# Softmax sums from a column of ones, a bias product of 128 rows and written order tables in a Flamingo layer

**Profile.** How to read it: one execution, slowest core, us unless ns; L and a number is a source line. 1 busy time by engine, 2 the same in 40 slices (tenths; PEclk the granted TensorE clock), 3 DMA queues, 4 the chain that set the end, 5 groups by cost and what they waited for, 6 DMA issues and landing times.

```text
span 283.9 us, 4499 instructions; the slowest of 8 cores (278.5 to 283.9 us)
## 1 busy us (share of the span) xinstructions
PE 268.3 (94%) x1471; PEld 223.8 (79%) x1471; DVE 193.0 (68%) x505; ACT 131.4 (46%) x268; POOL 195.1 (69%) x188
## 2 busy tenths in 40 slices
PE   7948999897999999999999999999999999999975
PEld 6737778676888888888888888888888888889964
DVE  3556999997979898896856577565572554546732
ACT  2453775783978587434443544343362222122310
POOL 7118779979869978898899698979789222122310
PEclk9995999999999999999999999999999999999999
DMA  6698255173742423034564135534120000010112
GB/s 134 180 247 256 73 188 150 54 215 99 197 150 74 121 76 119 1 111 141 150 186 148 42 104 140 160 75 99 53 70 0 0 2 0 0 39 37 40 74 111
DMA packets 16399, 29.23 MB, mean 103 GB/s; under 512 B 7339, under 2 KB 7595, under 8 KB 16376
## 3 DMA queue, kind: packets, MB, share of 16 engines
q1 hardware_dynamic: 16000, 28.93, 34.8%
q10 hardware_dynamic: 376, 0.01, 0.1%
HBM read 25.75 MB, written 3.18 MB: 102 GB/s over the span
## 4 chain that ended last, share of the span: by engine, by line
PE 75%; DVE 12%; DMA 8%; SPq 1%; issue 1%; POOL 1%; DVEq 0%; POOLq 0%
PE gu L1063 14%; PE gu L1065 14%; PE gu L1064 14%; PE down L1087 7%; PE down L1089 7%; PE down L1088 7%; PE tr L998 6%; DMA w_rows<-w_by_rows 3%; DMA x<-x 3%; PE att L1045 2%; DMA w_spread<-spread 2%; PE att L1032 2%; DVE w_scales L844 2%; DVE columns L870 2%; DVE columns L905 1%
## 5 line engine op out<-in xcount | busy, mean ns | idle before, releaser
L1063 PE MATMUL gu<-wgu_hi,xT_hi 128*128 128x512 f32 (+1 forms) x192 | 73.8, 384 | 0.1
L1065 PE MATMUL gu<-wgu_hi,xT_lo 128*128 128x512 f32 (+1 forms) x192 | 71.7, 373 | 0.0
L1064 PE MATMUL gu<-wgu_lo,xT_hi 128*128 128x512 f32 (+1 forms) x192 | 71.4, 372 | 0.0
L676 POOL TENSOR_TENSOR h<-h,scales 128x512 f32<-128x512 f32 (+2 forms) x27 | 24.4, 903 | 38.5 <-DVE scales L853 38.4
L823 ACT ACTIVATE h<-gu 128x256 f32<-128x256 f32 (+1 forms) x48 | 17.4, 366 | 62.7 <-PE gu L1065 48.0
L960 DVE TENSOR_TENSOR h<-gu,h 128x256 f32<-128x256 f32 (+1 forms) x48 | 18.7, 392 | 38.7 <-ACT h L823 38.5
L1065 PEld LDWEIGHTS gu<-wgu_hi,xT_lo 128*128 128x128 f32 x192 | 36.1, 188 | 6.6
L714 POOL TENSOR_TENSOR w_in<-codes,w_spread 128x1024 f32<-128x1024 f16 (+1 forms) x18 | 40.1, 2230 | 1.4 <-DVE codes L860 1.3
L1063 PEld LDWEIGHTS gu<-wgu_hi,xT_hi 128*128 128x128 f32 x192 | 36.4, 189 | 6.0 <-issue 0.2
L1064 PEld LDWEIGHTS gu<-wgu_lo,xT_hi 128*128 128x128 f32 x192 | 36.2, 189 | 5.8
L709 POOL TENSOR_TENSOR w_in<-w_in,w_spread 128x1024 f32<-128x1024 f32 (+1 forms) x18 | 34.4, 1915 | 8.9 <-DMA w_spread<-spread 8.8
(11 more groups left out here) (88 smaller groups left out, 480.2 us busy)
## 6 DMA issues: line engine op xcount, KB each, us to landing
w_rows<-w_by_rows SPq DMA_DIRECT2D x15, 512.0 KB, 4.3
w_in<-w_by_chunks SPq DMA_DIRECT2D x15, 512.0 KB, 4.3
w_spread<-spread SPq DMA_DIRECT2D x6, 512.0 KB, 5.3
w_spread<-spread SPq DMA_DIRECT2D x10, 256.0 KB, 3.7
x<-x SPq DMA_DIRECT2D x8, 256.0 KB, 5.0
out<-x SPq DMA_DIRECT2D x8, 256.0 KB, 2.0
spread<-w_scales SPq DMA_DIRECT2D x30, 32.0 KB
w_rows<-w_by_rows SPq DMA_DIRECT2D x3, 256.0 KB, 2.7
```

What stands on the lines that cost most here:

```text
L676: pool.tensor_tensor(blocks(buf), blocks(src[:, 0:n]), of_blocks(of[:, 0:n // BLOCK]), ALU.mult).then_inc(done, 1)
L1063: pe.matmul(dst, xT_hi[:, t, k, :], hi, start=(k == 0), stop=False)
L1064: pe.matmul(dst, xT_hi[:, t, k, :], lo, start=False, stop=False)
L1065: last = pe.matmul(dst, xT_lo[:, t, k, :], hi, start=False, stop=(k == KD - 1))
```

**Starting point.**

- Median time, 3 runs: 287.55 us (286.29 to 287.95)
- Profiled execution: 286.06 us
- Span of its slowest core: 283.9 us (cores: 278.5 to 283.9)
- PE, DVE, ACT, POOL busy: 268.3 (94%), 193.0 (68%), 131.4 (46%), 195.1 us (69%)
- Chain that ended last, by engine: PE 75%, DVE 12%, DMA 8%
- PE in 40 slices, busy tenths: 7948999897999999999999999999999999999975
- DVE in 40 slices: 3556999997979898896856577565572554546732
- POOL in 40 slices: 7118779979869978898899698979789222122310
- Granted PE clock in 40 slices: 9995999999999999999999999999999999999999

**Computes.**

```python
def _L0_xattn_ref(memory, query, seq_mask, b):        # 8 heads of 64; 77 keys
    Q = _split_heads(query, H) * depth ** (-0.5)
    k_mem, v_mem = jnp.split(memory, 2, axis=2)
    logits = jnp.einsum('bhqd,bhkd->bhqk', Q, K) + b[0]
    logits = logits + -1e+30 * (1.0 - mask)
    weights = jax.nn.softmax(logits, axis=-1)
    out = jnp.einsum('bhqk,bhkd->bhqd', weights, V)
...
def _L0_ffn_ref(x, w_gate, w_up, w_down):             # 512 -> 1408 -> 512
    gate = fp4_linear(x, w_gate)                      # both operands to a 4-bit grid, blocks of 16
    y = fp4_linear(x, w_up)
    h = jax.nn.silu(gate) * y
    return fp4_linear(h, w_down)
x = x + jnp.tanh(g_xattn[0]) * _L0_xattn_ref(ctx_2048, _layernorm(x, axis=-1), mask_BxS2_ik0, L0_xattn_b)
x = x + jnp.tanh(g_ffn[0]) * _L0_ffn_ref(_layernorm(x, axis=-1), L0_ffn_w_gate, L0_ffn_w_up, L0_ffn_w_down)
```

**Change tried.**

1. The exponentials go straight into sp and are transposed undivided. The values get a 65th column for each head, which is one where the slice's row is a key of that head and zero elsewhere; so the value product also makes the sums. Y then takes reciprocals of them, multiplies and adds. The stage RS is gone. GpSimd makes the ones in a stage O of one memset and two affine_selects for each of the three slices.
2. bias_rows and ones span 128 partitions in place of 33.
3. The search functions are gone; five tables, one for each engine's stages, stand in the file. Entries W in TensorE's table are keep_warm products: 129 in all, beside the 36 of the start that stay.

```diff
-def make_order(tiles):
...
-def kept_warm(order, tiles):
...
+def steps(table):
+
+    return [(step.rstrip("0123456789"), int(step[len(step.rstrip("0123456789")):])) for step in table.split()]
...
+VECTOR_STEPS = """
+LN0 B0 WS0 LN1 SM0 SM1 LN2 WS1 Y0 Y1 SM2 Z0 LN3 SM3 WQ0 WS2 Y2 Y3 SM4 XS0 Z1 SM5 LN4 WQ1 Y4 WS3 SM6 Y5 LN5
...
+GPSIMD_STEPS = """
+LP0 O0 LP1 LP2 WU0 XP0 LP3 WG0 WU1 WL0 XP1 XU0 LP4 WG1 WU2 LP5 XP2 XU1 XG0 WG2 WU3 XG1 LP6 WL1 WG3 WL2 WL3
...
+TENSOR_STEPS = """
+QT0 W5 SC0 W1 SC1 W8 PT0 W2 QT1 W13 PT1 PV0 W1 PV1 W2 SC2 W2 SC3 W4 PT2 QT2 W8 PV2 PT3 W4 PV3 W2 SC4 W2
...
-        bias_rows = idle_hi[0:REST + 1, 0:HALF_KEYS].rearrange("p (h k) -> p h k", k=KEYS)
-        ones = idle_hi[0:REST + 1, D:D + P]
+
+        bias_rows = idle_hi[:, 0:HALF_KEYS].rearrange("p (h k) -> p h k", k=KEYS)
+        ones = idle_hi[:, D:D + P]
...
+                if stage == "O":
+                    sums = v[:].rearrange("p j (e d) -> p j e d", d=DH + 1)[:, :, :, DH]
+                    pool.memset(sums, 1.0).then_inc(v_summing, 1)
+                    for s, heads in enumerate(SLICE_HEADS):
...
                 elif stage == "EX":
                     act.wait_ge(maxima_made, n + 1)
+                    if n >= 2:
+                        act.wait_ge(turn_filled, TURN["PT", n - 2] + 1)
                     for hd in range(HALF):
-                        logits = att[:, n % 2, hd * KEYS:(hd + 1) * KEYS]
-                        top = HALF * (n % 2) + hd
-                        act.activation(logits, logits, ACT.Exp, bias=negmax[:, top:top + 1]).then_inc(exp_made, 1)
+                        keys, top = slice(hd * KEYS, (hd + 1) * KEYS), HALF * (n % 2) + hd
+                        act.activation(sp[:, n % 2, keys], att[:, n % 2, keys], ACT.Exp, bias=negmax[:, top:top + 1]
+                                       ).then_inc(exp_made, 1)
...
-                elif stage == "RS":
-                    heads = slice(HALF * (n % 2), HALF * (n % 2 + 1))
-                    powers = of_keys(att[:, n % 2, 0:HALF_KEYS])
-                    dve.wait_ge(exp_made, HALF * (n + 1))
-                    dve.tensor_reduce(rowsum[:, heads], powers, AX.X, ALU.add).then_inc(rs_made, 1)
-                    dve.wait_ge(rs_made, 2 * n + 1)
-                    dve.reciprocal(rs[:, heads], rowsum[:, heads]).then_inc(rs_made, 1)
-                    dve.wait_ge(rs_made, 2 * n + 2)
-                    if n >= 2:
-                        dve.wait_ge(turn_filled, TURN["PT", n - 2] + 1)
-                    dve.tensor_tensor(of_keys(sp[:, n % 2, 0:HALF_KEYS]), powers, for_keys(rs[:, heads]), ALU.mult
-                                      ).then_inc(p_made, 1)
                 elif stage == "Y":
                     t, j = divmod(n, 2)
                     half = x1[:, t, HALF_COLS * j:HALF_COLS * (j + 1)]
+                    values, factors = of_values(att[:, j, 0:HALF_COLS + HALF]), rs[:, HALF * j:HALF * (j + 1)]
                     dve.wait_ge(pv_ps, n + 1)
-                    dve.tensor_tensor(half, att[:, j, 0:HALF_COLS], half, ALU.add).then_inc(x1_made, 1)
+                    dve.reciprocal(factors, values[:, :, DH]).then_inc(rs_made, 1)
+                    dve.wait_ge(rs_made, 2 * n + 1)
+                    dve.tensor_tensor(values[:, :, 0:DH], values[:, :, 0:DH],
+                                      factors[:, :, None].broadcast_to([P, HALF, DH]), ALU.mult).then_inc(rs_made, 1)
+                    dve.wait_ge(rs_made, 2 * n + 2)
+                    by_heads = half.rearrange("p (h d) -> p h d", d=DH)
+                    dve.tensor_tensor(by_heads, values[:, :, 0:DH], by_heads, ALU.add).then_inc(x1_made, 1)
...
                 elif stage == "PT":
-                    pe.wait_ge(p_made, n + 1)
+                    pe.wait_ge(exp_made, HALF * (n + 1))
...
-                        col = VALUE_COL[s] + (head - SLICE_HEADS[s][0]) * DH
-                        last = pe.matmul(att[:, n % 2, head * DH:(head + heads) * DH], spT[:, n % 2, s, :],
-                                         v[:, n % 2, col:col + heads * DH], start=(s == 0), stop=(s == SLICES - 1))
+                        col, width = VALUE_COL[s] + (head - SLICE_HEADS[s][0]) * (DH + 1), heads * (DH + 1)
+                        start = head * (DH + 1)
+                        last = pe.matmul(att[:, n % 2, start:start + width], spT[:, n % 2, s, :],
+                                         v[:, n % 2, col:col + width], start=(s == 0), stop=(s == SLICES - 1))
```

More of the change, by code:

```diff
@@ L60 @@
 SPLIT = {20, 21, 22}
-PACES, LATENCY, PATIENCE = (900, 2200, 5900, 4900, 200), 280, 100
-URGENT = {'W': -18600, 'G': -10900, 'D': 25100, 'B': -18600, 'S': 2000, 'Z': -11300, 'X': 2900, 'H': 15000, 'A': -77200, 'E': 35200, 'Q': -1400, 'L': 11300, 'Y': 10500, 'P': 32300}
 CODE_ROW, CODE_GAP, TOP_ROW, TOP_GAP = 32, 2, 4, 1
-ISSUE, FIRST_ISSUES = 550, 4200
-ARRIVAL = {"XD": 2300, "V": 2500, "WA": 2700, "WD": 3000, "WB": 2200, "WE": 2700}
 def gapped_size(n, row, gap):
@@ L168, in hT_slots @@
     return slot, after
[L171 to L280, removed]
@@ L284 @@
-TURN_READ = {"QT": "QC", "PT": "PC", "XT": "XL", "HT": "HL"}
-TABLE, TABLE_LOAD = {"EX": "exp", "SI": "silu"}, 1290
-KEEP, KEEP_NS, KEEP_MOST, KEEP_COLS = 0.7, 110, 24, 256
-def make_order(tiles):
[L300 to L342, removed]
-        order.append((start, len(order), s))
-        ready.remove(s)
-        for f in followers[s]:
-            missing[f] -= 1
-            if not missing[f]:
-                ready.append(f)
-    assert len(order) == len(stages)
-    return [s for _, _, s in sorted(order)]
@@ L353, in kept_warm @@
-def kept_warm(order, tiles):
-    stages = stages_of(tiles)
-    free, end, counts = {"SP": FIRST_ISSUES, "PE": 6000}, {}, {}
-    for s in order:
-        engine, ns, before = stages[s]
-        start = max([free.get(engine, 0)] + [end[b] + (LATENCY if stages[b][0] != engine else 60) for b in before])
-        if s[0] == "DN":
-            break
-        if engine == "PE":
-            counts[s] = min(int(KEEP * (start - free["PE"]) / KEEP_NS), KEEP_MOST)
-        free[engine] = start + ns
-        end[s] = free[engine] + ARRIVAL.get(s[0], 0)
-    return counts
+TURN_TAKEN = ("QT", "PT", "XT", "HT")
@@ new lines @@
+KEEP_COLS = 256
+SYNC_STEPS = """
+XD1 V0 XD2 WA1 WB0 WD0 WE0 XD3 WA2 WB1 WD1 WE1 XD4 WD2 WB2 WA3 XD5 WE2 WD3 WB3 XD6 WE3 WA4 XD7 WB4 WA5 WD4
+WE4 WD5 WB5 WA6 WE5 WA7 WD6 WB6 WE6 WA8 WB7 WD7 WE7 WA9 WB8 WE8 WA10 WB9 WD8 WD9 WA11 WE9 WD10 WB10 WE10
+WA12 WB11 WD11 WE11 WD12 WA13 WB12 WE12 WB13 WA14 WD13 WE13 WA15 WB14 WE14 WD14 WB15 WA16 WD15 WE15 WB16
+WD16 WE16 WA17 WD17 WB17 WE17 OS0 OS1 OS2 OS3 OS4 OS5 OS6 OS7
+"""
+VECTOR_STEPS = """
+LN0 B0 WS0 LN1 SM0 SM1 LN2 WS1 Y0 Y1 SM2 Z0 LN3 SM3 WQ0 WS2 Y2 Y3 SM4 XS0 Z1 SM5 LN4 WQ1 Y4 WS3 SM6 Y5 LN5
@@ new lines @@
+Z2 SM7 XS1 XQ0 Y6 WQ2 LN6 Y7 SM8 XQ1 XL0 SM9 Z3 WS4 Y8 WQ3 Y9 SM10 XL1 SM11 XS2 Z4 Y10 WS5 Y11 XQ2 SM12
+XS3 SM13 Z5 LN7 XQ3 XL2 WS6 HM0 HM1 XS4 WQ4 XL3 HM2 Y12 HS0 XQ4 XS5 Y13 HM3 HQ0 HS1 XQ5 SM14 WS7 XL4 HM4
+HL0 XL5 WQ5 SM15 HM5 Z6 HS2 HQ1 WS8 XS6 Y14 HQ2 Y15 HL1 HM6 XQ6 Z7 HM7 HS3 HL2 WQ6 XS7 HM8 HQ3 HM9 WS9 XQ7
+DO0 WQ7 XL6 HS4 HM10 DO1 WS10 XL7 HM11 HL3 HQ4 HS5 HM12 HL4 WQ8 HM13 HS6 HQ5 WS11 HM14 DO2 WQ9 HL5 HM15
+HQ6 HS7 DO3 HM16 WS12 HQ7 HM17 HS8 WQ10 HQ8 HL6 HM18 HM19 WS13 HS9 DO4 HL7 HM20 HQ9 WQ11 HM21 HS10 WS14
@@ new lines @@
+HM22 HM23 HQ10 DO5 HL8 HS11 WQ12 WQ13 DO6 HM24 HQ11 WS15 HM25 HL9 HS12 WS16 HM26 WQ14 HM27 DO7 HQ12 HL10
+HL11 HS13 HM28 DO8 HQ13 HM29 WQ15 HS14 HM30 HQ14 HM31 WQ16 HL12 DO9 HS15 HL13 HM32 HQ15 HM33 DO10 HS16
+HL14 HQ16 WS17 HM34 HL15 DO11 HM35 HS17 HM36 HM37 DO12 HQ17 HS18 HM38 HL16 WQ17 DO13 HQ18 HM39 HL17 HS19
+HQ19 HM40 DO14 HS20 HM41 HQ20 DO15 HL18 HS21 HM42 HM43 HS22 DO16 HL19 HQ21 HL20 HS23 HQ22 DO17 HL21 HM44
+HQ23 HL22 HS24 HM45 HQ24 DO18 HS25 HL23 HL24 DO19 HM46 HQ25 HM47 HS26 DO20 HQ26 HL25 DO21 HL26 DO22 DO23
@@ new lines @@
+"""
+GPSIMD_STEPS = """
+LP0 O0 LP1 LP2 WU0 XP0 LP3 WG0 WU1 WL0 XP1 XU0 LP4 WG1 WU2 LP5 XP2 XU1 XG0 WG2 WU3 XG1 LP6 WL1 WG3 WL2 WL3
+XU2 XP3 XG2 XP4 XU3 WU4 XG3 LP7 XP5 WU5 XU4 WG4 HU0 XG4 XU5 HG0 HU1 XG5 WU6 WL4 WG5 XP6 HG1 HU2 WL5 HG2
+XU6 WU7 XG6 XP7 HU3 WG6 XU7 HG3 XG7 WG7 HU4 WL6 WL7 HG4 WU8 HU5 WG8 HG5 WU9 HU6 WL8 WG9 HG6 HU7 WU10 WL9
+HG7 HU8 WG10 HG8 WU11 HU9 HG9 WG11 WU12 HU10 WL10 HG10 HU11 WG12 WU13 WL11 WG13 HG11 WL12 WL13 WU14 HU12
+WG14 HG12 WL14 WU15 HU13 HG13 WU16 WG15 HU14 HG14 HU15 HG15 WG16 HU16 WL15 WL16 HG16 HU17 HG17 WU17 HU18
@@ new lines @@
+WG17 HG18 HU19 WL17 HU20 HG19 HG20 HU21 HU22 HG21 HU23 HG22 HG23 HU24 HG24 HU25 HG25 HU26 HG26
+"""
+SCALAR_STEPS = """
+Q0 QC0 EX0 Q1 PC0 EX1 PC1 Q2 QC1 EX2 WR0 PC2 EX3 QC2 PC3 XN0 WC0 Q3 EX4 WR1 PC4 EX5 PC5 QC3 XR0 Q4 EX6 XN1
+WC1 PC6 EX7 WR2 PC7 QC4 Q5 XR1 XH0 EX8 XN2 PC8 EX9 WR3 PC9 QC5 Q6 WC2 XH1 EX10 EX11 PC10 WC3 PC11 QC6 XR2
+XN3 EX12 EX13 XR3 XH2 PC12 SI0 XN4 SI1 WR4 PC13 XH3 Q7 SI2 XN5 XR4 QC7 WC4 SI3 HR0 WR5 XR5 SI4 XH4 HH0 HR1
```

(87 more changed lines are left out.)

**Predicted.** VectorE was taken to limit the kernel early (it and GpSimd full from 40 to 60 us), TensorE from about 80 us. Savings of 4.3 us on VectorE and 1.0 on the bias product, 5.3 in all: 287.55 to 282.2 us, range 277 to 287.

**Effect.** New time over old: 0.935, so faster.

The changed kernel takes 268.63 us (267.95 to 269.67, 4 runs) against 287.69 us before (286.29 to 287.95): a ratio of 0.935, 95% interval 0.9307 to 0.9393, so 19.1 us less. The profiled execution took 269.67 us; its slowest core spans 267.6 us, the others 264.8 us or more.

A forecast was written before the change was run, and what follows sets the result against it.

The forecast's parts named there:

- the order itself should move little: Order tables: eight gate/up units done when attention ends at 110 us in the old order, eight in the new; no gain counted.
- VectorE's saving: Attention units on VectorE: 1.12 us removed, reciprocal about 0.18 and product 0.40 added, net about 0.54 us a unit.
- the 4.3 us that were to come forward from eight units: VectorE-limited stretch: about 0.54 us saved in each of eight or so units brings forward TensorE's filling up and the end.
- its way to be wrong: GpSimd keeps the weight pieces in place and fewer keep_warm products cost TensorE several us: about 290 us; slower given 0.10.
- The bias product: TensorE, 128 rows for 33: 0.34 to about 0.14 us, 0.2 saved each, about five where TensorE is full, 1.0 us.
- The feared loss by fewer keep_warm products: TensorE: 165 keep_warm products in place of 219 cost several us at the lower clock, part of the 290 us case.

**Why the prediction was wrong.**

The forecast was 282.2 us (277 to 287), faster; measured were 268.63 us. The direction was right, and the size was between a quarter and a third of what came. The direction was right partly by luck: what the forecast rested on, the new arithmetic, gives 0.6% on the old order tables.

**The main cause.** The gain comes from the new order tables, together with the arithmetic that they were made for. With the new arithmetic on the old tables the kernel took 285.53 us, and with the new tables 268.63: 16.9 of the 19.1 us. The time is the start of the first gate/up product plus TensorE's nearly full work behind it. That start moved from 72.49 to 60.77 us, 11.7 of the 16.3 us between the two spans.

Before, two chains ended just ahead of that product. GpSimd finished the fourth weight piece at 72.35 us, and TensorE's own products ahead of it waited for VectorE's division until 72.19. In the changed kernel GpSimd finishes the piece at 60.2 us, ahead of steps that nothing urgent needs, and TensorE comes to the product through its own table at 60.77.

GpSimd's part was put back alone: this piece's last step went behind five other stages in GpSimd's table, and one more small stage moved with it. The first gate/up product then came at 68.74 us, with TensorE idle for 8.29 us until GpSimd released it, and the kernel took 280.72 us, 12.1 us more. So the gain needs GpSimd's new order. That it is enough is not shown, because the other engines' tables were not put back one by one.

**The step that failed: "the order itself should move little".** The prediction compared how many gate/up units are done when attention ends, eight in both orders, and took that for the same order. That count says nothing on when TensorE begins them. What had to be read was when the first one's last input arrives, from which engine, and what stands ahead of it in TensorE's own table. The new arithmetic on the old orders took 285.53 us, with the first gate/up product at 72.38 us, waiting for GpSimd. The orders, which were given nothing, are worth 16.9 us with this arithmetic.

**VectorE's saving was sized rightly for a unit and put on the wrong path.** Forecast were 0.54 us a unit; measured are 0.50. But the 4.3 us that were to come forward from eight units did not come by themselves: on the old orders the savings on VectorE and on TensorE together gave 1.9 us (285.53 us against a median of 287.4 before). GpSimd was just as full as VectorE in the same window (19.10 and 19.08 of 20 us). With the division gone, the transposes ahead of the first gate/up product came 1.2 us earlier, and TensorE then stood idle for 0.87 us until GpSimd released it. The prediction named this as half of its way to be wrong, that GpSimd keeps the weight pieces where they are; on the old orders that is what happened.

**The arithmetic still matters, by way of the order.** The old arithmetic on the new orders took 297.46 us, 3.1% slower than before by the ratio of the runs: the transposes waited for VectorE's division, TensorE's clock fell, and the first gate/up product came at 85.36 us. With the search's old constants, told only of the new stages, the new arithmetic took 281.38 us. So with the orders tried here, the arithmetic gives 0.6% on the old tables and 2% on tables fitted with the old constants, and the 6.5% came only with the new tables; the two parts do not add up.

**The bias product was under-sized.** Forecast were 0.2 us for each of five units behind the point where TensorE fills up, 1.0 us in all. With 33 rows put back alone the kernel took 271.63 us, 3.0 more. The bias product itself goes from 0.34 to 0.13 us, as forecast (0.14), but the four score products behind it shrink too, from 0.63 to 0.53: 0.31 us a unit. Not five but four units lie behind the first gate/up product before, and three in the changed kernel, 0.9 us. What the forecast left out is the units ahead of it: the first gate/up product comes at 61.89 us with 33 rows and at 60.77 with 128. About 0.8 us behind it stays unexplained.

**The feared loss by fewer keep_warm products did not come.** These are the small products that only keep TensorE busy. With 165 in place of 219, the mean granted clock of the cores is 0.994 to 1.000 after, against 0.982 to 1.000 before. Before, TensorE stood idle on the slowest core for 3.68 us until 22.60 us, behind a residual sum that VectorE's table had put after the statistics of a tile still being loaded, and its granted clock was 0.50 of full speed from 22.6 to 26 us. The new table has that sum first. After, the slowest core's clock fell between 7 and 14 us, to 0.74 and 0.77, where the other cores kept 1.00.

What remains open is how the 11.7 us divide among the tables of the engines, and whether the old arithmetic has an order as good as the new one's: its run used the new tables with the division put in, not tables searched for it.

**What to carry to other kernels.**

Where one engine is full to the end, look for the instruction with which that begins and follow back its last input, through each engine's in-order queue, that of the full engine too: what stands ahead of it there without being needed is the gain to look for. Two such chains can end together, as here at 72.19 and 72.35 us, and then shortening one of them brings little. When a change brings new order tables, compare the queues step by step up to that instruction, on every engine, and not by what has been done at some later mark. A saving on one of two full engines moved little here (1.9 us) until the queues were reordered with it.

**What the runs showed of the hardware.**

A product of 33 rows was slower than the same one of 128, and so were the products behind it. Behind the first gate/up product the bias product took 0.34 us from start to start with 33 rows and 0.13 with 128. The same four score products took 0.63 us behind it with 33 rows and 0.53 with 128, while the bias product's weight load took nearly the same (183 and 187 ns).

An idle TensorE was paid for twice. With the fourth weight piece put late on GpSimd, TensorE stood without work for 8.29 us, then ran the next 5 us at a granted clock of 0.51 of full speed (1.2 in place of 2.4 GHz), and its work behind the first gate/up product took 209.3 us in place of 206.8.
